# A selective scan on one chip: 12 of the 96 products with the C row made by GpSimd instead of VectorE, and one decay wait moved to the first half scan

## What was changed

In the 12 steps of `POOL_C`, GpSimd multiplies the state with the C row. It reads that row from SBUF, in the two buffers of the `AHEAD` decays, where SyncE replicates it from DRAM (two transfers of 64 partitions each, as for a B row); the C rows are therefore stored to DRAM as well. TensorE does not replicate the C row for these steps, and its sum waits for GpSimd. In all 12 the next scan is a split one. The decay half that goes into the place of a split scan's first half waits for `scan_mid`, the end of the first half scan, and no longer for the whole scan; this holds for all 30 split scans.

```diff
+SPLITS = [g for g in FIRST if FIRST[g] % DA_RING == DA_RING - 1]
+POOL_C = [17, 34, 37, 40, 61, 69, 81, 84, 87, 90, 93, 94]
...
+        def dve_products(g):
+            return g - len([c for c in POOL_C if c < g])
...
             def store_bc(t):
                 sp.wait_ge(bcs_done, 2 * t + 2)
-                sp.dma_start(d["bc"][t], bcs[0:BC, :]).then_inc(bc_out[t], 16)
+                sp.dma_start(d["bc"][t, 0:BC], bcs[0:BC, :]).then_inc(bc_out[t], 16)
...
+            def store_c(t):
+                sp.dma_start(d["bc"][t, BC:2 * BC], bcs[BC:2 * BC, :]).then_inc(c_out[t], 16)
+
+            def load_c(c):
+
+                k = POOL_C.index(c)
+                _, s, t, _ = place(c)
+                used = [a for a in AHEAD if a < c]
+                if used:
+                    sp.wait_ge(scan_done, used[-1] + 1)
+                if k >= 2:
+                    sp.wait_ge(hC_pool, k - 1)
+                sp.wait_ge(c_out[t], 16)
+                for q in range(2):
+                    sp.dma_start(dAx[LO * q:LO * q + LO, k % 2, :],
+                                 d["bc"][t, BC + q * NS + s].partition_broadcast(LO)).then_inc(csb_in[k % 2], 16)
...
             for g in range(R_RING, STEPS):
                 if g == STORE_AT:
                     store_bc(1)
+                    store_c(1)
                 sp.wait_ge(first_dBx if g == R_RING else dBx_done, max(g - R_RING, 1))
                 load_b(g)
+                if g - 1 in POOL_C:
+                    load_c(g - 1)
...
+                if g in POOL_C:
+                    return
                 if g:
-                    pe.wait_ge(hC_done, g)
+                    pe.wait_ge(hC_done, dve_products(g))
...
-                pe.wait_ge(hC_done, g + 1)
+                if g in POOL_C:
+                    pe.wait_ge(hC_pool, POOL_C.index(g) + 1)
+                else:
+                    pe.wait_ge(hC_done, dve_products(g + 1))
...
                 if q >= DA_RING:
-                    act.wait_ge(scan_done, HALVES[q - DA_RING][0] + 1)
+                    last, part_of = HALVES[q - DA_RING]
+                    if last in SPLITS and part_of == 0:
+                        act.wait_ge(scan_mid, SPLITS.index(last) + 1)
+                    else:
+                        act.wait_ge(scan_done, last + 1)
...
+                used = len([c for c in POOL_C if c < g])
+                if used:
+                    act.wait_ge(hC_pool, used)
                 nc.scalar.activation(dAx[:, n % 2, :], dt[:, i % DT_RING, :], ACT.Exp,
...
+            def times_c(c):
+
+                k = POOL_C.index(c)
+                pool.wait_ge(csb_in[k % 2], 32 * (k // 2 + 1))
+                pool.wait_ge(scan_done, c + 1)
+                h = hst[:, c % H_RING, :]
+                pool.tensor_tensor(h, h, dAx[:, k % 2, :], ALU.mult).then_inc(hC_pool, 1)
+
             for g in range(1, STEPS):
...
                 beside(g)
+                if g - 3 in POOL_C:
+                    times_c(g - 3)
+            for c in POOL_C:
+                if c + 3 >= STEPS:
+                    times_c(c)
...
             def times_c(g):
+                if g in POOL_C:
+                    return
                 dve.wait_ge(scan_done, g + 1)
-                dve.wait_ge(crep_mm, g + 1)
+                dve.wait_ge(crep_mm, dve_products(g + 1))
```

More of the change, by code:

```diff
@@ L236, in mamba @@
         bc_out = [sem(f"m_bc_out{t}") for t in range(TURNS)]
+        c_out = [sem(f"m_c_out{t}") for t in range(TURNS)]
+        csb_in = [sem(f"m_csb_in{n}") for n in range(2)]
         cres_in = [sem(f"m_cres_in{t}") for t in range(TURNS)]
@@ L258, in mamba @@
         hC_done = sem("m_hC_done")
+        hC_pool = sem("m_hC_pool")
         sum_mm = sem("m_sum_mm")
@@ L349, in _ @@
             load_b(2)
+            store_c(0)
             for g in range(R_RING, STEPS):
@@ L673, in take_bc @@
                     act.wait_ge(bc_out[0], 16)
+                    act.wait_ge(c_out[0], 16)
                     act.wait_ge(cres_in[0], 16 * 3)
@@ L1947, in build_program @@
     d["feat"] = nc.dram_tensor("feat", [L, C], F32).ap()
-    d["bc"] = nc.dram_tensor("bc", [TURNS, BC, L], F32).ap()
+    d["bc"] = nc.dram_tensor("bc", [TURNS, 2 * BC, L], F32).ap()
     build(nc, d)
```

## The computation

```python
xh = silu(conv(xh)); dbl = xh @ xpw.T
dt = softplus(dbl[..., :12] @ dtw + dtb)
Bm, Cm = dbl[..., 12:28], dbl[..., 28:44]          # 16 states
def step(s, inp):                                   # over 1024 tokens
    xt, dtt, bt, ct = inp
    s = s * exp(dtt[:, :, None] * A) + (dtt * xt)[:, :, None] * bt[:, None, :]
    return (s, einsum('bds,bs->bd', s, ct))
y = (ys + xh * dsk) * silu(z); out = y @ opw.T
x = x + x * sigmoid((row + col + diag + anti) / 4)
# then one full attention and two neighbourhood attentions
```

## Where the time went without the edit

| | |
|---|---|
| time, median of 3 | 593.24 us (591.52 to 594.45) |
| profiled execution | 593.07 us, span 591.3 us on core 3 |
| spans of the 8 cores | 583.9 to 591.3 us |
| busy, whole span | PE 505.8, DVE 454.6, POOL 325.1, ACT 296.6 us |
| DVE scans, L1031 (60 of 128x1024) | 136.9 us, 2282 ns each |
| DVE half scans, L1034 and L1038 (30 each) | 36.4 and 38.5 us |
| DVE scans with the decay in SBUF, L1027 (6) | 23.9 us, 3977 ns each |
| DVE products with C, L1007 (96) | 114.7 us, 1195 ns each |

### One profiled run, no edit

How to read it: one execution, slowest core, us unless ns; L and a number is a source line. 1 busy time by engine, 2 the same in 40 slices (tenths; PEclk the granted TensorE clock), 3 DMA queues, 4 the chain that set the end, 5 groups by cost and what they waited for, 6 DMA issues and landing times. The chain is left out here.

```text
span 591.3 us, 6988 instructions; the slowest of 8 cores (583.9 to 591.3 us)
## 1 busy us (share of the span) xinstructions
PE 505.8 (86%) x2426; PEld 267.5 (45%) x2426; DVE 454.6 (77%) x450; ACT 296.6 (50%) x565; POOL 325.1 (55%) x217
## 2 busy tenths in 40 slices
PE   4895696999997976799979776987999989999996
PEld 3432232323322322355323222542666786986794
DVE  1557799999999989899998999999834435553552
ACT  1558557356364483574576433443114524674274
POOL 3157699868975689889865987770330006000300
PEclk9897699999999999899978999999999998899888
DMA  8327855563574564745864377531115000000000
GB/s 200 81 59 133 191 150 152 145 177 90 157 189 136 136 148 110 177 112 147 182 162 106 93 188 182 144 104 37 40 39 199 1 1 1 3 1 1 3 1 14
DMA packets 22355, 61.99 MB, mean 105 GB/s; under 512 B 7184, under 2 KB 8016, under 8 KB 22064
## 3 DMA queue, kind: packets, MB, share of 16 engines
q1 hardware_dynamic: 21552, 60.36, 39.4%
q0 software_dynamic: 768, 1.18, 1.3%
HBM read 59.50 MB, written 1.25 MB: 103 GB/s over the span
## 5 line engine op out<-in xcount | busy, mean ns | idle before, releaser
L905 POOL TENSOR_TENSOR m_dBx<-m_dtx,m_brep 128x1024 f32<-128x1024 f32 x95 | 226.4, 2394 | 58.3 <-DMA m_brep<-bc 18.2
L488 PE MATMUL m_acc<-m_hst,ident 128*128 128x512 f32 x384 | 188.1, 614 | 1.6 <-DVE m_zs L1012 1.5
L703 ACT ACTIVATE m_dA<-m_dt,m_aneg 128x512 f32<-128x512 f32 x180 | 117.3, 682 | 133.7 <-DVE m_hst L1031 86.7
L1031 DVE TENSOR_TENSOR_SCAN m_hst<-m_dA,m_dBx 128x1024 f32<-128x1024 f32 x60 | 136.9, 2282 | 8.4 <-ACT m_dA L703 5.2
L1007 DVE TENSOR_TENSOR m_hst<-m_hst,m_crep 128x1024 f32<-128x1024 f32 x96 | 114.7, 1195 | 2.6 <-PE m_crep L474 2.6
L474 PE MATMUL m_crep<-m_cpart,m_pick 128*128 128x512 bf16 x192 | 60.1, 396 | 60.6 <-DVE m_hst L1007 55.4
L488 PEld LDWEIGHTS m_acc<-m_hst,ident 128*128 128x128 f32 x384 | 75.2, 197 | 67.1 <-issue 49.5
L1567 POOL COPY t_xw<-t_xnp 97x100 f32<-97x100 f32 (+2 forms) x66 | 15.5, 283 | 101.4 <-DVE t_xnp L1682 101.4
L474 PEld LDWEIGHTS m_crep<-m_cpart,m_pick 128*128 128x128 bf16 x192 | 11.9, 98 | 128.0 <-DVE m_hst L1007 98.4
L1038 DVE TENSOR_TENSOR_SCAN m_hst<-m_dA,m_hst,m_dBx 128x512 f32<-128x512 f32 x30 | 38.5, 1282 | 1.2 <-ACT m_dA L703 0.2
L1034 DVE TENSOR_TENSOR_SCAN m_hst<-m_dA,m_dBx 128x512 f32<-128x512 f32 x30 | 36.4, 1213 | 2.2 <-POOL m_dBx L905 2.2
(11 more groups left out here) (276 smaller groups left out, 722.5 us busy)
## 6 DMA issues: line engine op xcount, KB each, us to landing
m_brep<-bc SPq DMA_DIRECT2D x192, 256.0 KB, 4.3
t_table<-in_table SPq DMA_DIRECT2D x1, 1526.0 KB, 7.8
m_cw<-in_convw SPq DMA_DIRECT2D x2, 672.0 KB, 7.1
t_table<-in_table SPq DMA_DIRECT2D x1, 1045.5 KB, 10.1
m_cres<-m_bcs SPq DMA_DIRECT2D x6, 128.0 KB, 2.6
m_hst<-in_w_in SPq DMA_DIRECT2D x1, 672.0 KB, 5.8
m_wout<-in_wout SPq DMA_DIRECT2D x1, 576.0 KB, 10.4
m_brep<-in_inv_flip SPq DMA_DIRECT2D x1, 512.0 KB, 3.7
```

Of the source, the lines that this page charges most:

```text
L488: mm = pe.matmul(half(acc, h), ident[:, :], half(hst[:, g % H_RING, :], h), start=s == 0, stop=s == NS - 1)
L703: nc.scalar.activation(dA_half(q), half(dt[:, i % DT_RING, :], h), ACT.Exp, scale=aneg[:, t, j, s:s + 1]).then_inc(dA_done, 1)
L905: pool.tensor_tensor(dBx[:, g % B_RING, :], dtx[:, i % DTX_RING, :], brep[:, g % R_RING, :], ALU.mult).then_inc(dBx_done, 1)
L1031: dve.tensor_tensor_scan(out, dA[:, a:a + L], inp, 0.0, ALU.mult, ALU.add).then_inc(scan_done, 1)
```

## Forecast, written ahead of the run

VectorE was taken as the bound from first scan to last. Twelve removed products at 1.15 us give 13.8 us, less 1.5 us for lag, a gain of 12.3 us: 581.0 us, range 577.5 to 585.5.

## Timing with the edit

The changed kernel takes 600.14 us, the median of 8 runs (596.4 to 632.96), and the kernel before 592.51 us (590.76 to 598.11). The prediction was 581.0 us, 577.5 to 585.5.

What follows compares the result with a forecast made beforehand.

Steps and rivals of the forecast that it cites:

- That VectorE is the bound, and that a removed product is worth 1.1 to 1.2 us: VectorE, busy 11.96 of 12 us, sets the pace; each product moved off it saves 1.1 to 1.2 us if nothing else holds the scan.
- From the first scan to the last: The whole span in which the prediction took the kernel to be bound by VectorE.
- That the decay would be ready: At chosen steps ScalarE's 0.65 us decay half may start when the first half scan ends, 1.28 us before the second ends.
- 12 x 1.15 us: Gross gain on VectorE from the 12 removed products, 13.8 us.
- That GpSimd has room for 29 us in 58 us of idle time: GpSimd takes 12 more operations of about 2.39 us, 29 us in all, beside 58 us of idle time.
- They start as soon as the scan is done, so TensorE's sum isn't delayed: GpSimd's products start right after the scan, earlier than VectorE's product came, so TensorE's sum is not delayed.
- I took off 1.5 us: Deduction from the gain for lag in the dense end and at steps 43 to 48, where GpSimd has extra work.
- the rings do what I said of them: Most of the dense end's lag goes into the rings of four dBx and three B rows.
- The strongest way to the other side: C rows delay B rows, GpSimd falls behind, VectorE waits about 1.2 us at each of 12 steps: 594 us; slower 0.02.
- 256 KB of transfers per step: Transfer load claimed per step; four instead of three in 9.1 us of the dense end would fill the queues.
- the measured share of 0.71: How busy the transfer queues were in the profile before the change, at 187 GB/s.
- The chance of 0.02 for slower: Probability given to a slower kernel, beside 0.93 for faster by over 0.5% and 0.05 for within 0.5%.

## Review

### Why the prediction was wrong

The forecast was 581.0 us; the kernel took 600.14, a ratio of 1.0107 to the kernel before where 0.98 was expected.

**The main cause.** Six of the 12 products, those in the steps 17 to 69, make GpSimd late in places where TensorE and ScalarE wait for it in the order of their programs, and VectorE behind them. With the six products of the end (steps 81 to 94) alone the kernel took 585.4 us, 14.8 us less than with all 12 (13.3 by the ratios to the kernel before, which are 0.9883 and 1.0107), where the other six should have brought about 7. The larger part, about 8 us (8.5 by the medians, 7.7 by the ratios), is due to two waits in SyncE's program: the C rows of steps 34 and 69 go into the buffers of decays that the scans of steps 32 and 66 have still to read, and their loads stand ahead of B rows that GpSimd needs sooner. With those two rows in a place of their own, and nothing else changed, the kernel took 591.6 us, and the four steps from 36 to 40 took 13.1 instead of 17.8 us; at the other wait only 0.6 us came back. Most of the rest, 5.6 us, hangs on the products of steps 40, 61 and 69: without them, too, the kernel took 586.0 us.

**That VectorE is the bound, and that a removed product is worth 1.1 to 1.2 us: right at most steps.** At steps 34, 61 and 69 the stretch got shorter by 1.1 us, and the dense end, steps 80 to 95, by 5.1 us for five products. "From the first scan to the last" was read from two stretches of the dense end and does not hold: between 70 and 410 us of its profile the kernel before has five waits of VectorE for a decay, 5.2 us in sum.

**That the decay would be ready: right in the dense end, wrong at steps 17, 37 and 40.** In the dense end the half decay of 0.69 us ran beside the second half scan, released by the first, and the next scan followed with no gap (385.17 to 386.37 us in the trace of the changed kernel). At step 40 a scan had waited 1.61 us for its decay already in the kernel before, as ScalarE had other work, and with the product gone it waited 2.69 us: the product brought nothing. Step 37 brought 0.4 us, with the C rows apart, and step 17 nothing. So of the forecast 12 x 1.15 us, some 3 us were not there to be had. The moved wait was not tried with everything else unchanged, but in the kernel with the six products of the end the steps before 80 had it and no product moved: it won 0.6 us ahead of the scan of step 20 and nothing that shows elsewhere.

**That GpSimd has room for 29 us in 58 us of idle time: the main step that failed.** The sum over the whole kernel was right and said nothing of when. Around steps 43 to 49 GpSimd had no idle time in the kernel before; one product more, 2.36 us, moved its subtraction back by just that, ScalarE's wait for it grew from 3.0 to 5.3 us and VectorE's behind it from 1.6 to 3.8 us. I took off 1.5 us for these places and for the dense end together; the dense end cost next to nothing, and the stretches from steps 44, 64 and 72 on (four steps each, median of the 8 cores) grew by 2.3, 2.6 and 2.5 us. In the second of these, 2.0 us are the scan of step 66, whose inputs are both in SBUF: it took 4.4 instead of 2.5 us on all 8 cores, as a GpSimd operation now began just before it. The forecast had no term for that.

**"They start as soon as the scan is done, so TensorE's sum isn't delayed": wrong.** A product starts when GpSimd gets to it. At step 34 it stood behind two late dBx (the inputs of later scans that GpSimd also makes): TensorE idled 4.74 us, needed 3.78 us for a sum that takes 1.88 elsewhere, replicated the next C row only after it, and VectorE waited 4.50 us. The Trainium skill, Perfetto Trace Analysis, in the section on the Tensor Engine Instruction, says that the execution queues of VectorE, ScalarE and GpSimd are strictly first in, first out; the trace agrees, as the product of step 34, whose scan ended near 192 us, starts at 198.62 us, behind the dBx of 194.02 us.

**The wait that was not followed.** The diff shows the C row's load waiting for the last scan of the decays' steps. The prediction has no term for this wait, though steps 34 and 69 are two and three steps behind such scans, while SyncE works about four steps ahead. It held SyncE for 11.3 us at step 34 on the slowest core. The same two waits put into the kernel before cost nothing (592.9 us, ratio 1.0004): GpSimd waited 7.3 us for a B row, and the rings of four dBx and three B rows took it up. So the rings do what I said of them, for the dBx. They don't cover the product: TensorE's sum of it stands ahead of the replication of the C row two steps on, which has a single buffer.

**The strongest way to the other side** was named as C rows that delay B rows in the same queue, with GpSimd behind around step 44 and in the dense end, and 594 us. The order in the queue and step 44 were right. The dense end was not: with the transfers 0.85 to 0.95 busy it ran at full pace, and at step 34 the queue was not full, it stood waiting. Near step 61, though, the traces show B rows late behind a C row with nothing held: GpSimd waited 3.1 to 5.5 us for one on six of the 8 cores of the kernel with the C rows apart. The forecast counted 256 KB of transfers per step; it is two transfers of 256 KB each, 512 KB, but its conclusion was drawn from the measured share of 0.71 and does not change. The chance of 0.02 for slower was far too small for a change that ties five programs together at 12 places.

### What to carry to other kernels

Idle time of an engine is room only where and when it lies: before giving it work, look at its timeline around each place, and follow who waits for what stands behind. Before counting a removed operation, see at each place what the next one waits for besides: at three of the 12 steps it was the decay. A load that must wait for a buffer doesn't wait alone; everything behind it in the issuing program waits too, so for each such load compare the scan it waits for with how far ahead that program runs. And a ring protects what it holds: a result without one, in the order of a second engine, passes on lateness at once.

### What the runs showed of the hardware

A scan with both inputs in SBUF takes longer by what is left of the GpSimd operation that was running when it began. On core 0 of the kernel before, 0.33 us were left at the scan of 298.84 us, and it takes 2.47; 1.48 us were left at that of 293.05 us, and it takes 3.62: in both, 2.14 us on top. Both kernels have six such scans on each core. For five of them, on all 8 cores of both kernels, what is on top of the rest is 2.14 to 2.15 us (2.26 in one of the 80); the first, of step 10, takes 2.3 us more on 14 of the 16, as much as one further operation of GpSimd.

```profile
292.17 2.36 POOL L905 TENSOR_TENSOR m_dBx<-m_dtx,m_brep 128x1024 f32<-128x1024 f32 x1 [0.36 <-DVE m_hst L1031]
293.05 3.62 DVE L1027 TENSOR_TENSOR_SCAN m_hst<-m_dAx,m_dBx 128x1024 f32<-128x1024 f32 x1
...
296.81 2.36 POOL L905 TENSOR_TENSOR m_dBx<-m_dtx,m_brep 128x1024 f32<-128x1024 f32 x1 [2.29 <-DVE m_hst L1027]
...
298.84 2.47 DVE L1027 TENSOR_TENSOR_SCAN m_hst<-m_dAx,m_dBx 128x1024 f32<-128x1024 f32 x1
```

The 60 whole scans with the decay in PSUM take 2.28 us in the mean in both kernels, so GpSimd's 12 products did not slow them. The Trainium skill, GPSIMD Engine Reference, Specifications, says that GpSimd shares its SBUF interfaces with VectorE, with contention when a VectorE instruction has two SBUF inputs; the trace agrees, with 3.62 against 2.47 us.

A gap in TensorE's work cost twice. From 196 to 208 us on core 0 of the changed kernel its granted clock was 0.72 of full speed; in the same steps of the kernel with the C rows apart (187 to 200 us) it was 1.00; after the gap of 4.74 us the sum of four matmuls took 3.78 us at the lower level, 1.2 GHz, where it takes 1.88 at 2.4 GHz. That is 1.9 us on top of the wait. The mean clock over the cores was lower too, 0.944 in the runs of the changed kernel and 0.959 in those of the kernel before.
